# Project 640 of 2176 tokens ahead of gate/up and the rest between its steps; cast gate/up integers from DRAM straight into the tile ring

### What is the reference?

```python
xn = _layernorm(x, axis=-1)
# attention: H=16 heads, G=2 key/value groups, W=256 window, D=64, stride W//2
q1 = xn @ Wq1; q2 = xn @ Wq2; k1 = xn @ Wk1; k2 = xn @ Wk2; v = xn @ Wv
q1, k1 = _rope(q1, k1, sin, cos); q2, k2 = _rope(q2, k2, sin, cos)
a = attn(win(q1), win(k1h), win(vh)) - lam * attn(win(q2), win(k2h), win(vh))
a = a[:, :Lx]          # the nw*W window rows, laid end to end, cut to Lx
s = a @ Wout + bout
# network: HIDDEN=3072, weights int32 times 1/127
h = silu(xn @ wg.T) * (xn @ wu.T)
g = silu(h @ wd.T)
return x + s * g
```

### Which lines change?

A first block of 640 tokens is projected ahead of the groups, in beats of the same ring of banks ("P" a weight half on 512 tokens, "S" both halves on 128, "V" and "W" the values). The three other blocks of 512 tokens are projected inside the gate/up phase of groups 0 to 2, a pair of "P" beats after every second weight tile. Their weight pairs are cast again for each block, into the same ring as gate/up, which now has four tiles and is filled from the integers in DRAM by GpSimd's queue in all four groups; the bf16 copy `scr_gu` is gone. The copy for down stays, cast within the first group. A projected half is now one PSUM bank, which VectorE multiplies by two tables at once; GpSimd adds once. The buffers of the projections share space with those of down and output. Queries are stored in another layout and loaded 128 tokens at a time.

```diff
-PBS = ([(0, j) for j in range(5)] + [(1, j) for j in range(5)]
-       + [(0, j) for j in range(5, 9)] + [(1, j) for j in range(5, 9)]
-       + [(2, j) for j in range(9)]
-       + [(b, j) for j in range(9) for b in (3, 4)])
...
-BEATS = []
-for _g in range(4):
-    for _m in range(24):
-        for _h in range(2):
-            BEATS += [("G", _g, _m, _h), ("U", _g, _m, _h)]
-    for _h in range(2):
-        for _i in range(8):
-            _m = _i if _h == 0 else 7 - _i
-            BEATS += [("D0", _g, _m, _h), ("D1", _g, _m, _h), ("D2", _g, _m, _h), ("O", _g, _m, _h)]
...
+JORD = [8, 0, 4, 1, 5, 2, 6, 3, 7]
+def _beats():
+    out, gs, ds = [], [], []
+    for j in JORD:
+        out += [("P", 0, j, 0), ("P", 0, j, 1), ("S", 0, j, 0)]
+    out += [("V", 0, 0, 0), ("W", 0, 0, 0)]
+    for g in range(4):
+        gs.append(len(out))
+        for m in range(24):
+            for h in range(2):
+                out += [("G", g, m, h), ("U", g, m, h)]
+            if g < 3 and m % 2 == 0 and 4 <= m <= 20:
+                j = JORD[(m - 4) // 2]
+                out += [("P", g + 1, j, 0), ("P", g + 1, j, 1)]
+            if g < 3 and m == 5:
+                out.append(("V", g + 1, 0, 0))
+        ds.append(len(out))
+        for h in range(2):
+            for i in range(8):
+                m = i if h == 0 else 7 - i
+                out += [("D0", g, m, h), ("D1", g, m, h), ("D2", g, m, h), ("O", g, m, h)]
+    return out, gs, ds
...
 def ub(u):
-    return (15 * u) // 8 if u < 64 else 121 + (5 * (u - 64)) // 2
-U_AT = {}
+    if u < 64:
+        return GS[0] + 5 + 2 * u
+    if u < 192:
+        return GS[0] + 134 + (11 * (u - 64)) // 4
+    return GS[0] + 486 + (5 * (u - 192)) // 2
...
+    seq, at = [], []
+    for i in range(5):
+        seq.append(("A", i))
+        at.append(None)
+    for i in range(8):
+        seq.append(("F", i))
+        at.append(None)
+    for g in range(4):
+        if g < 3:
+            for i in range(4):
+                seq.append(("A", 5 + 4 * g + i))
+                at.append(GS[g] + (-2 if g == 0 else -8) + 4 * i)
+        if g < 3:
+            for i in range(8):
+                seq.append(("F", 8 * (g + 1) + i))
+                at.append(DS[g] - 6 + 7 * i)
+    return seq, at
...
+LOAD_AT, STAT_AT, NORM_AT, TR_AT = {}, {}, {}, {}
+for _s in range(5, NR):
+    _r = 3 * (_s - 5) - 1 if _s < 13 else ROW_AT[_s]
+    LOAD_AT[max(_r, 0)] = _s
+    STAT_AT[_r + 3] = _s
+    NORM_AT[_r + 4] = _s
+    TR_AT[_r + 6] = _s
...
+CAST_AT = {}
+for _t in range(4, NT):
+    CAST_AT.setdefault(WT[_t - 4][3] + 2, []).append(_t)
+CONV_AT = {GS[0] + 6 + 12 * m: m for m in range(8)}
...
+def _q_beat(ch):
+    if ch < 3:
+        return ROT_B[17] + 3 + ch
+    at = ub(16 * (ch - 3) + 7) + 2
+    return max(at, ROT_B[ROTS_THROUGH[(ch - 1) // 4] - 1] + 4) if ch >= 5 else at
...
-    scr_gu = ap("scr_gu", [24, 128, 2048], BF16, "Internal")
     scr_wd = ap("scr_wd", [8, 128, 3072], BF16, "Internal")
-    scr_q = ap("scr_q", [2, 8, 128, AW], BF16, "Internal")
+    scr_q = ap("scr_q", [8, 128, 2, AW], BF16, "Internal")
...
-        a_sb = [sb(f"a_sb{i}", [128, 8, 512], BF16) for i in range(3)]
-        xna = [sb(f"xna{i}", [128, 8, 512], BF16, over=o_a + 8192 * i) for i in range(3)]
+        a_sb = [sb(f"a_sb{i}", [128, 8, 512], BF16) for i in range(2)]
+        tab_s = sb("tab_s", [128, 3, 128], F32, over=o_a)
         xn_fm = sb("xn_fm", [128, 8, 1024], BF16)
-        wgu = [sb(f"wgu{i}", [128, 16, 128], BF16) for i in range(3)]
-        o_wd = at[0]
+        wgu = [sb(f"wgu{i}", [128, 16, 128], BF16) for i in range(4)]
+        o_z = at[0]
         wd_sb = [sb(f"wd_sb{i}", [128, 24, 128], BF16) for i in range(3)]
...
+        gg = [sb(f"gg{i}", [128, 512], F32) for i in range(2)]
+        prod = sb("prod", [128, 512], F32)
+        xt = [sb(f"xt{i}", [128, 512], F32) for i in range(3)]
+        xna = sb("xna", [128, 8, 512], BF16, over=o_z)
+        tab_sb = sb("tab_sb", [128, 3, 512], F32, over=o_z + 8192)
+        r_e = [sb(f"r_e{i}", [128, 2, 512], BF16, over=o_z + 14336 + 2048 * i) for i in range(2)]
+        r_o = [sb(f"r_o{i}", [128, 2, 512], BF16, over=o_z + 18432 + 2048 * i) for i in range(2)]
+        eo = [sb(f"eo{i}", [128, 2, 512], BF16, over=o_z + 22528 + 2048 * i) for i in range(3)]
...
-                def load_gu(i):
-                    if i >= 3:
-                        e.wait_ge(s_ff, FFN_OF(GB(i - 3) + 3) + 1)
-                    if i < 24:
-                        e.wait_ge(s_cv[i % 8], 16 * (i // 8 + 1))
-                    e.dma_start(out=wgu[i % 3][:], in_=scr_gu[i % 24]).then_inc(s_w[i % 3], 16)
...
+                def load_q(ch):
+                    b = 0 if ch < 5 else (ch - 1) // 4
+                    for s in range(3):
+                        e.wait_ge(s_eo[s], EO_TOT[ROTS_THROUGH[b] - 1][s])
+                    if ch >= 3:
+                        e.wait_ge(s_s, 16 * (ch - 3) + 8)
+                    for h in range(2):
+                        for o in range(2):
+                            p0 = 64 * h + 32 * o
+                            e.dma_start(out=q_sb[ch % 3][p0:p0 + 32].rearrange("f p (j c) t -> f (p j) c t", c=2),
+                                        in_=scr_q.rearrange("j (c h f) o t -> h o f j c t", c=2, h=2)[
+                                            h, o, :, :, :, 128 * ch:128 * ch + 128]).then_inc(s_q[ch % 3], 16)
 
...
+                def cast_weights(t):
+                    key, x, _, _ = WT[t]
+                    if t >= 4:
+                        e.wait_ge(s_ff, FFN_OF(WT[t - 4][3]) + 1)
+                    src = wgu_i[key[2]] if key[0] == "gu" else wqk[key[2]]
+                    e.dma_start(out=wgu[x][:].rearrange("p (x a) b -> p x (a b)", x=4),
+                                in_=src.rearrange("p (x k) -> p x k", x=4),
+                                max_dma_last_dim=2048).then_inc(s_wc[x], 16)
+                def convert_down(m):
+                    e.dma_start(out=scr_wd[m].rearrange("p (a k) -> p a k", a=6),
+                                in_=wd_i[m].rearrange("p (a k) -> p a k", a=6),
+                                max_dma_last_dim=2048).then_inc(s_cv[m], 16)
...
+                    if b in (0, 3, 6):
+                        load_pair(JORD[6 + b // 3])
+                    if b == 9:
+                        e.dma_start(out=wv_sb[:].rearrange("p a b -> p (a b)"), in_=wv).then_inc(s_wv, 16)
+                    if b in (11, 14, 18, 22):
+                        cast_weights((11, 14, 18, 22).index(b))
...
+                def project(b):
+                    _, blk_, j, o = BEATS[b]
+                    take_bank(RB[b][0])
+                    if blk_ == 0:
+                        w, src = w_pair[j], xna0
+                        if o == 0:
+                            e.wait_ge(s_wp[j], 16)
+                            e.wait_ge(s_ax, 5)
+                    else:
+                        _, x, n, _ = WT[WT_OF["p", blk_, j]]
+                        w, src = wgu[x][:].rearrange("p (k o) c -> p k o c", o=2), xna
+                        if o == 0:
+                            e.wait_ge(s_wc[x], 16 * n)
+                            if j == JORD[0]:
+                                for par in range(2):
+                                    e.wait_ge(s_xt[par], XT_UP(SEQ_OF["A", CH0(blk_) + 3], par))
+                    for k in range(8):
+                        ins = e.matmul(ring_bank(RB[b][0]), w[:, k, o, :], src[:, k, 0:512],
+                                       start=(k == 0), stop=(k == 7))
+                        if k == 7:
+                            ins.then_inc(s_ff, 1)
...
+                def rope(b):
+                    _, blk_, j, o = BEATS[b]
+                    i = ROT_OF[b + 1 - o]
+                    e.wait_ge(s_ff, FFN_OF(b) + 1)
+                    if o == 0:
+                        if j == JORD[0]:
+                            e.wait_ge(s_tab, 16 * (blk_ + 1))
+                        if i >= 2:
+                            e.wait_ge(s_rq, i - 1)
+                    src = ring_bank(RB[b][0]).unsqueeze(1).to_broadcast([128, 2, 512])
+                    turn((r_o if o else r_e)[i % 2][:], src, tab_sb[:, 1 - o:3 - o, :], j).then_inc(s_dr, 1)
```

More of the change, by code:

```diff
@@ L37 @@
[L37 to L61, removed]
@@ L102 @@
+BEATS, GS, DS = _beats()
 NB = len(BEATS)
+POS = {bt: b for b, bt in enumerate(BEATS)}
 NU = 256
@@ L108, in ub @@
 def ub(u):
-    return (15 * u) // 8 if u < 64 else 121 + (5 * (u - 64)) // 2
-U_AT = {}
+    if u < 64:
[3 more added lines that the diff above has]
+    return GS[0] + 486 + (5 * (u - 192)) // 2
+U_AT, S_AT = {}, {}
 for _u in range(NU):
     U_AT.setdefault(ub(_u), []).append(_u)
+    S_AT.setdefault(ub(_u if _u < 64 else _u - _u % 2), []).append(_u)
 V_AT = {}
 for _q in range(NQD):
-    V_AT.setdefault(ub(4 * _q + 3) + LV, []).append(_q)
+    _b = ub(4 * _q + 3) + LV
+    _near = [b for b in range(_b, _b + 6) if b in S_AT]
```

(199 more changed lines are left out.)

436 lines of the change are left out of this document (166 added, 270 removed).

### What does the profiler show before the change?

One profiled execution on the slowest core, in us unless ns is written; L12 is line 12 of the kernel. 1 busy time (PEld: TensorE's weight loads), 2 busy tenths in 40 slices (PEclk: granted clock), 3 DMA queues, 4 the chain that ended last, 5 costly groups with the idle time before them and its releaser, 6 DMA issues.

```text
span 1641.4 us, 26953 instructions; the slowest of 8 cores (1619.9 to 1641.4 us)
## 1 busy us (share of the span) xinstructions
PE 1432.8 (87%) x7394; PEld 602.8 (37%) x7394; DVE 930.3 (57%) x1578; ACT 776.6 (47%) x2442; POOL 763.1 (46%) x1324
## 2 busy tenths in 40 slices
PE   2878352309999999999999999999999999999998
PEld 1334121103444443444444434444433444444443
DVE  1755242215777776566666665666666566666521
ACT  2222101005767665555656555655655555555520
POOL 1644342214555676544444665444456654444531
PEclk9898676758999999999999999999999999999999
DMA  9679989993447497644345886433377934333543
GB/s 214 146 142 171 193 147 134 113 135 94 104 124 179 116 255 191 184 98 124 101 91 145 242 211 150 120 91 102 92 209 187 246 98 116 91 91 71 157 140 122
DMA packets 254725, 235.39 MB, mean 143 GB/s; under 512 B 182769, under 2 KB 208754, under 8 KB 254066
## 3 DMA queue, kind: packets, MB, share of 16 engines
q1 hardware_dynamic: 248960, 206.10, 50.5%
q0 software_dynamic: 4672, 25.99, 12.1%
q10 hardware_dynamic: 946, 1.58, 0.4%
HBM read 190.85 MB, written 44.56 MB: 143 GB/s over the span
## 4 chain that ended last, share of the span: by engine, by line
PE 77%; DMA 11%; SPq 7%; issue 2%; DVE 1%; POOL 1%; ACT 1%; ACTq 0%; POOLq 0%; DVEq 0%
PE ps L638 41%; PE ps L655 20%; PE ps L669 7%; PE ps L606 5%; DMA scr_q<-eo 4%; SPq L350 4%; PE ps L562 3%; DMA bo_sb<-bout 2%; PE ps L623 2%; DMA xrow<-x_ffn 2%; SPq L394 2%; DMA tab_sb<-tab 2%; SPq L355 1%; DMA xn_fm<-xr 1%; DMA dT<-d_sb 0%
## 5 line engine op out<-in xcount | busy, mean ns | idle before, releaser
L638 PE MATMUL ps<-xn_fm,wgu 128*128 128x512 bf16 x3072 | 699.2, 380 | 33.0 <-DMA xn_fm<-xr 33.0
L873 ACT ACTIVATE p_sb<-ps,negm 128x256 bf16<-128x256 f32 x1024 | 475.7, 478 | 420.2 <-DVE negm L734 387.1
L501 POOL TENSOR_SCALAR p_sb<-p_sb,rz 128x256 bf16<-128x256 bf16 x512 | 247.6, 484 | 537.3 <-DVE rz L739 537.3
L638 PEld LDWEIGHTS ps<-xn_fm,wgu 128*128 128x128 bf16 x3072 | 285.1, 98 | 400.1 <-issue 84.1
L734 DVE TENSOR_REDUCE negm<-ps 128x4 f32<-128x1024 f32 x256 | 312.5, 1221 | 206.4 <-PE ps L606 206.1
L655 PE MATMUL ps<-h_sb,wd_sb 128*128 128x512 bf16 x1536 | 351.9, 380 | 0.0
L503 POOL TENSOR_SCALAR p_sb<-p_sb,rz,lamt 128x256 bf16<-128x256 bf16 x512 | 293.4, 573 | 0.0
L562 PE MATMUL ps<-xna,w_pair 128*128 128x512 bf16 (+1 forms) x720 | 157.2, 384 | 117.4 <-DVE r L725 115.4
L861 ACT ACTIVATE th<-ps,zbias 128x512 f32<-128x512 f32 x256 | 176.5, 689 | 129.7 <-PE ps L655 69.3
L873 ACT ACTIVATION_READ_ACCUMULATOR p_sb<-ps,negm 128x1 f32 x1024 | 214.0, 209 | 0.0
L655 PEld LDWEIGHTS ps<-h_sb,wd_sb 128*128 128x128 bf16 x1536 | 143.7, 98 | 181.9 <-issue 19.5
(11 more groups left out here) (50 smaller groups left out, 586.6 us busy)
## 6 DMA issues: line engine op xcount, KB each, us to landing
wgu<-scr_gu SPq DMA_DIRECT2D x96, 512.0 KB, 3.8
wd_sb<-scr_wd SPq DMA_DIRECT2D x43, 768.0 KB, 6.0
xrow<-x_ffn SPq DMA_DIRECT2D x32, 512.0 KB, 5.5
xt<-x_res SPq DMA_DIRECT2D x64, 256.0 KB, 3.8
out<-xt SPq DMA_DIRECT2D x64, 256.0 KB, 3.2
scr_gu<-wgu_i POOLq DMA_DIRECT2D x24, 512.0 KB, 9.8
xrow<-x_attn SPq DMA_DIRECT2D x17, 512.0 KB, 13.5
scr_q<-eo SPq DMA_DIRECT2D x128, 64.0 KB, 7.1
```

The lines of the kernel that those rows point to most:

```text
L501: e.tensor_scalar(p_sb[r][:, h, 0, :], p_sb[r][:, h, 0, :], rz[:, r, 2 * h:2 * h + 1], CY, ALU.mult, ALU.mult)
L638: ins = e.matmul(ring_bank(RB[b][0]), wgu[i % 3][:, 8 * up + k, :], xn_fm[:, k, 512 * half:512 * half + 512], start=(k == 0), stop=(k == 7))
L873: ins = e.activation(p_sb[u % 4][:, h, p, :], score_ps(u)[:, h, p, :], AF.Exp, bias=negm[:, u % 4, i:i + 1], scale=1.0, accum_out=zs[:, u ...
```

### How fast was the old version?

| | |
|---|---|
| span of the profiled execution, slowest core (core 5) | 1641.4 us |
| profiled execution, all cores | 1619.9 to 1641.4 us |
| granted TensorE clock, median of each die | 0.947 and 0.946 |
| TensorE busy | 1432.8 us (87%) |
| VectorE, ScalarE, GpSimd busy | 930.3, 776.6, 763.1 us |
| longest single wait of TensorE from 300 to 800 us | 33.0 us, gate/up for `xn_fm` |
| bytes moved by DMA | 235.39 MB, mean 143 GB/s |

### What happened to the run time?

Change in run time: -5.7%.

The changed kernel takes 1544.53 us (median of 1542.76 to 1550.27) against 1637.52 us before: a ratio of 0.943, 95% interval 0.940 to 0.946. The profiled executions are 1544.4 and 1641.4 us on their slowest cores.

What follows compares the result with a forecast made beforehand. Matmuls bound the kernel from 400 us on, and DMA the changed opening: 120 to gate/up + 1266 + 99 moved matmuls = 1485, less 3 for profile excess, plus 20 for waits, gives 1502 us, range 1460 to 1570.

Steps and rivals of the forecast that it cites:

- Gate/up begins near 375 us before and runs about 1266 us: In the kernel before the change, gate/up was read as starting near 375 us and running about 1266 us to the end.
- The opening becomes a DMA matter of 95 us, and with latencies gate/up starts at 120 us: Before gate/up: thirteen half-MB casts, thirteen row chunks, tables and stores make about 95 us; with latencies, gate/up starts at 120.
- The moved matmuls cost 99 us: Three later projection blocks, 432 matmuls at 0.228 us, move into the stretch without idle time and lengthen it by 99 us.
- 20 us for waits: Added 20 us because gate/up tiles become casts of about 4 us instead of 2.1 us loads, and first scores wait.
- Casts of 190 us in 230 us of work in the first group: In the first group, casts make some 190 us of all DMA engines' time in about 230 us of work.
- The first scores wait for queries: First attention scores wait for queries to be stored and loaded; no size of its own, part of the added 20 us.
- The way to be slower, one cast queue limiting all groups: If tiles take 17.5 us and two overlap, 123 take 1076 us against 880 of matmuls: near 1680 us; slower 0.05.

### Why was the prediction right in its direction and range, and 42 us short in time?

The main cause of the gain is the shorter opening, the time up to the first gate/up matmul: 99.5 us instead of 372.4. 1536 of 2176 tokens' projections no longer stand ahead of it, and the DMA queues no longer cast bf16 copies there (gate/up's copy is gone, down's is cast in the first group). Either part undone costs about half of the gain: with the projections moved but a bf16 copy of gate/up kept (cast for the most part in the first group) the kernel took 1591.9 us (ratio 0.972), with everything of the change but the move, so all projections in front, 1589.2 us (0.973), with both 1544.5 us (0.943). Fewer and larger query stores, the reworked rope and the later cast of down's copy are in all three, and no run took them away. Behind the opening two stretches follow: the first gate/up phase, up to the first down matmul, and the rest. Of the 273 us, 97 us come back there as TensorE work and 79 us as new idle time, for which the DMA load of the first gate/up phase is the largest cause that was shown.

- **Gate/up begins near 375 us before and runs about 1266 us: right.** 372.4 and 1269.0 us.
- **The opening becomes a DMA matter of 95 us, and with latencies gate/up starts at 120 us: right in kind, 20 us too long.** It starts at 99.5 us, with a DMA share of 1.08, so the queues' times add up to 107 us there, more than the 95 of the sum; the 25 us added for latencies didn't come on top. That bytes set the length fits the run with the copy kept: 24 us more of DMA time in the opening, 21 us more of opening. It isn't all bytes: VectorE waited 22.3 us there for GpSimd's sums.
- **The moved matmuls cost 99 us: right.** They are 101.0 us busy; TensorE's work behind the opening grew by 96.7 us (45.6 in the first gate/up phase and 51.1 after it).
- **20 us for waits: this step failed.** The idle time behind the opening grew by 79.3 us: from 0.4 to 49.8 us in the first gate/up phase, from 10.4 to 40.3 us after it. With these terms the sum closes: 99.5 + 1269 + 96.7 + 79.3 = 1544.5 us. The waits were 59 us too small and the opening 20 us too long; that the second made up for a third of the first is luck.
- **Casts of 190 us in 230 us of work in the first group: the size was right, the account incomplete.** In the first gate/up phase, 292 us long, the casts took 186 us of all 16 DMA engines (63.6%), TensorE's work was 242 us. But the hardware queue needs the same engines for another 136 us (46.6%), and 186 + 136 = 322 us didn't fit into 242. The prediction held the casts alone against the matmuls. With seven of the eight down casts left out (41 us of DMA time at the rate of that stretch) the kernel took 1515.4 us, 29 us less; the phase's idle time fell from 49.8 to 28.3 us, and TensorE's wait for the attention's transposes from 26.7 to 3.1 us.
- **The first scores wait for queries: right, 14.5 us.** It isn't a term to be struck out by itself. With the attention placed later and denser the wait vanished, one of 19.0 us behind a row load took its place, and the kernel took 1572.1 us. The row came no later than in the changed kernel (its statistics ran at 133.24 and 133.25 us): the wait for queries had hidden it. With two of the first three query loads moved later the wait for queries stayed at 16.4 us and the kernel took 1552.8 us.
- **Waits at the turns of the groups were not foreseen.** At the second turn from gate/up to down a row load issued late behind SyncE's other loads held VectorE for 15.6 us and TensorE for 11.2. With two row loads per group issued earlier the kernel took 1537.7 us, about 7 us less: the rest of the execution was 14 us shorter, the first gate/up phase 6 us longer, and part of the wait turned into one for transposes and down weights.
- **The way to be slower, one cast queue limiting all groups: it didn't happen.** A gate/up tile lands in 6.9 us, not 17.5, and from 900 to 1000 us TensorE is busy 100.00 of 100 us beside such casts. They aren't free there: with tiles loaded from a bf16 copy the stretch from the first down matmul on was 20 us shorter in the profiled execution.

The transposes' landing time fits a statement of the Trainium skill, DMA: Bandwidth & Descriptors, section "Queues, rings and completion order": each DMA engine goes round robin between the queues that have work, a packet at a time. By that rule a queue that is kept full by casts slows every packet of the other. The traces agree: as many transposes of the same size (24 and 25) landed in the first gate/up phase in 3.1 us beside no casts (the kernel before), 6.6 us beside 19.25 MB of them (seven down casts left out) and 9.2 us beside 24.76 MB (the changed kernel), with the hardware queue itself at 47.3, 40.9 and 46.6%. The order in which an engine takes its packets is not in these traces.

What stays open: 28 us of idle time in the first gate/up phase with seven down casts left out, of which the wait for the first queries is 16. Bytes and the order of SyncE's queue act together there, and no run took them apart. Nor did a run look into the largest wait behind that phase, 18.0 us in seven waits of the scores for the softmax on ScalarE (5.7 us were left with the two row loads earlier, which was not aimed at it).

### What carries over to other kernels?

Work that is moved out of a DMA-bound opening into a matmul-bound stretch costs its own time there and carries its transfers along: add up all queues of the stretch that receives it, at the cost per MB that the trace shows for each, and hold the sum, not one queue, against the matmuls. Where it came out at 322 us against 242, the small transfers between dependent steps (here the attention's transposes) became the largest wait. And a wait that was removed alone in such a stretch came back, in whole or in part, as another, while 41 us of DMA time removed there brought 29 us.

### What did the runs show of the hardware that was not expected?

The DMA share goes above 1: 1.11 over 292 us and 1.30 from 175 to 200 us, where the shares of the queues are added. So 1.0 isn't the ceiling of this number, and a sum of queue times is a bound on the work only roughly: from 400 to 500 us the share was 1.02 and TensorE was busy 98.87 of 100 us.

Issuing is not free under load. A transpose that SyncE issues in 1.22 us at 719 us took 12.06 us at 172 us, right behind four query loads, though another took 1.22 us at 164 us in the same full stretch; and eight query transfers of 128 KB took 17.64 us from 105.9 us on. In that time nothing else of SyncE's queue starts, and that is how a row load, a table and the transposes came late. The query loads have rows of 256 bytes after the change and 512 before; the Trainium skill, DMA: Bandwidth & Descriptors, section "Specifications", gives 512 bytes as the least size for full rate. By that rule the new layout costs DMA time, but no run here changed the row size alone.
